# Order and banks of the projections ahead of an attention selection

## The diff under test

Projection of a batch: keys first, into bank 7, and queries second, into bank 6, where queries were first in bank 5 and keys in bank 6. The mean of the keys no longer has a matmul of its own: the sum of x is written as a 376th column of the turned x, so that the key projection yields it as its last column. Stacking two pairs of heads was one step of eight matmuls; it is now two steps of four, the key half and the query half, and score units stand between them. The values of batches 2 and 3 are projected during the first selection, into banks 5 and 4. The score unit of batch 3 that stood before the selection comes after it has begun. The orders of TensorE, ScalarE and VectorE are rewritten for this, up to the start of attention; the rest of them is as before, but for one `s3` of TensorE and VectorE that comes later.

```diff
-KSUM = 400
+LATE_V = 2
...
-    "a0 a0 a0 a0 s0 s0 a0 s0 a0 s0 s0 a1 s0 s0 a1 a1 s0 s0 s0 a1 s0 s0 s1 a1 s1 s1 s1 a2 s1 a1 s1 s1 a2 a2 s1 s1 "
-    "s1 a2 s1 s1 s2 a2 s2 s2 s2 a3 a2 s2 s2 s2 s2 a3 s2 a3 s2 s2 s2 a3 c0 c0 s3 c0 c0 c0 c0 c0 c0 c0 a3 c0 a3 s3 "
-    "c0 c0 f0 f0 c0 f0 s3 f0 f0 s3 f0 f0 f0 s3 f0 f0 f0 s3 f0 f0 f0 s3 f0 f0 f0 f0 f0 s3 f0 f0 f1 s3 c0 f0 f1 s3 "
-    "f0 f0 f1 f1 s3 f0 f1 f1 s3 f0 f0 f0 f1 f1 f1 f1 f1 c1 f1 f1 k0 c1 f1 f1 f1 f1 k0 f1 f1 k0 f1 k0 k0 f1 k0 f2 "
...
+    "a0 a0 a0 a0 a0 s0 s0 a0 s0 a0 s0 s0 a1 s0 a0 s0 a1 s0 s0 a1 s0 a1 s0 a1 s0 s1 s1 a1 s1 a1 s1 s1 a2 s1 a1 s1 "
+    "a2 s1 s1 a2 s1 a2 s1 a2 s1 s2 s2 a2 s2 a2 s2 s2 a3 s2 s2 a3 s2 s2 a3 s2 s2 s2 a3 c0 a3 a3 a3 c0 c0 c0 c0 c0 "
+    "c0 c0 c0 a2 c0 s3 a3 c0 c0 f0 f0 c0 f0 s3 f0 f0 s3 f0 f0 f0 s3 f0 f0 f0 s3 f0 f0 f0 s3 f0 f0 f0 f0 f0 s3 f0 "
+    "f0 f1 s3 c0 f0 f1 s3 f0 f0 f1 f1 s3 f0 f1 f1 s3 f0 f0 s3 f0 f1 f1 f1 f1 f1 c1 f1 f1 k0 c1 f1 f1 f1 f1 k0 f1 "
...
-    "a0 a0 a0 f0 a0 a0 a0 a1 a1 a1 a1 a1 a2 a1 a2 a2 a2 a2 a2 a3 f0 a3 a3 a3 a3 a3 f0 f0 f0 f0 f0 f0 f0 f0 f0 f0 "
+    "a0 a0 a0 f0 a0 a0 a1 a0 a1 a1 a1 a1 a2 a1 a2 a2 a2 a2 a3 a3 f0 a3 a3 a3 a2 a3 f0 f0 f0 f0 f0 f0 f0 f0 f0 f0 "
...
-    "a0 a0 s0 s0 s0 s0 s0 s0 k0 m0 s0 a1 s0 a1 s0 s0 s0 s0 s1 s1 k1 s1 s1 k0 s1 k2 s1 m0 s1 a2 s1 a2 s1 s1 s1 s1 "
-    "s2 m0 s2 s2 s2 s2 s2 s2 s2 s2 a3 k1 s2 a3 k0 s2 s2 s3 k0 c0 c0 c0 c0 c0 k1 c0 c0 c0 k3 k2 c0 c0 k3 c0 c0 c0 "
-    "c0 s3 f0 f0 s3 m0 f0 f0 f0 s3 s3 f0 k2 f0 f0 s3 k3 f0 f0 f0 f0 f0 s3 m0 f0 f0 f0 f0 f0 s3 k1 f0 f0 f0 f1 s3 "
...
+    "a0 a0 s0 s0 s0 s0 s0 s0 k0 m0 s0 s0 a1 s0 a1 s0 s0 s0 s1 s1 k1 s1 s1 k0 s1 k2 s1 m0 s1 s1 a2 s1 a2 s1 s1 s1 "
+    "s2 m0 s2 s2 s2 s2 s2 s2 s2 a3 s2 a3 k1 s2 k0 s2 s2 k0 c0 c0 c0 c0 c0 k1 c0 c0 c0 k3 k2 c0 c0 k3 c0 c0 c0 c0 "
+    "s3 f0 f0 s3 m0 f0 f0 f0 s3 s3 f0 k2 f0 f0 s3 k3 f0 f0 f0 f0 f0 s3 m0 f0 f0 f0 f0 f0 s3 k1 f0 f0 f0 f1 s3 f0 "
...
+        def value_bank(b):
+            return 4 if b == B - 1 else 5
+
...
-                    pe.wait_ge(s_end, 2)
                     pe.wait_ge(s_w0, 16)
                 else:
-                    pe.wait_ge(A["v"], b)
+                    pe.wait_ge(A["stack"], HP * b)
                 pe.wait_ge(A["xT"], b + 1)
-                mm(ps[:, 5, 0:NE], wqkv[:, 0:C], xT[u][:], start=True, stop=True).then_inc(A["q_proj"], 1)
-                mm(ps[:, 4, KSUM:KSUM + 1], wqkv[:, C:2 * C], xsum[:, b:b + 1], start=True, stop=True).then_inc(A["k_mean"], 1)
-                yield
-                if b:
-                    pe.wait_ge(A["stack"], HP * b)
-                mm(ps[:, 6, 0:NE], wqkv[:, C:2 * C], xT[u][:], start=True, stop=True).then_inc(A["k_proj"], 1)
+                mm(ps[:, 7, 0:NE], wqkv[:, C:2 * C], xT[u][:], start=True, stop=True).then_inc(A["k_proj"], 1)
+                yield
+                mm(ps[:, 6, 0:NE], wqkv[:, 0:C], xT[u][:], start=True, stop=True).then_inc(A["q_proj"], 1)
                 yield
                 if b == 0:
                     pe.wait_ge(s_sel, 1)
+                else:
+                    pe.wait_ge(A["v"], min(b, LATE_V))
                 for p0 in (0, 2):
-                    pe.wait_ge(A["q_lo"], b + 1)
-                    pe.wait_ge(A["k_lo"], b + 1)
                     if p0:
                         pe.wait_ge(A["stack"], HP * b + 2)
-                    for k, n in enumerate("qk"):
+                    for k, n in ((1, "k"), (0, "q")):
+                        pe.wait_ge(A[n + "_lo"], b + 1)
                         for part in range(2):
                             for p in (p0, p0 + 1):
                                 rows = slice(2 * DK * p, 2 * DK * p + 2 * DK)
                                 last = mm(ps[:, 4 + 2 * (p % 2) + k, 0:NE], sel[rows, 2 * k + part, :], parts[n][part][rows, :],
                                           start=(part == 0), stop=(part == 1))
-                                if k and part:
+                                if n == "q" and part:
                                     last.then_inc(A["pair"], 1)
-                    yield
-                pe.wait_ge(A["stack"], HP * b + 3)
+                        yield
+                pe.wait_ge(A["stack"], HP * (b if b < LATE_V else B - 1) + 3)
                 for t in range(NT):
-                    last = mm(ps[0:TP, 5, C * t:C * t + C], xT[u][:, TP * t:TP * t + TP], wqkv[:, 2 * C:3 * C], start=True, stop=True)
+                    last = mm(ps[0:TP, value_bank(b), C * t:C * t + C], xT[u][:, TP * t:TP * t + TP], wqkv[:, 2 * C:3 * C], start=True, stop=True)
                 last.then_inc(A["v_proj"], 1)
                 yield
 
...
             def project(b):
                 u = b % 2
                 act.wait_ge(A["x_turned"], b + 1)
-                fn(xT[u][:, 0:N], ps[:, 4, 0:N], ACT.Identity, accum_out=xsum[:, b:b + 1]).then_inc(A["xT"], 1)
+                fn(xT[u][:, 0:N], ps[:, 4, 0:N], ACT.Identity, accum_out=xT[u][:, N:N + 1]).then_inc(A["xT"], 1)
                 yield
                 if b:
                     act.wait_ge(A["pair"], HP * b)
+                act.wait_ge(A["k_proj"], b + 1)
+                fn(kneg[:, b:b + 1], ps[:, 7, N:N + 1], ACT.Copy, scale=-1.0 / N).then_inc(A["kneg"], 1)
+                act.wait_ge(A["kneg"], b + 1)
+                fn(parts["k"][0][:], ps[:, 7, 0:NE], ACT.Identity, bias=kneg[:, b:b + 1]).then_inc(A["k_hi"], 1)
+                yield
                 if b == 0:
                     act.wait_ge(s_w0, 16)
                 act.wait_ge(A["q_proj"], b + 1)
-                fn(parts["q"][0][:], ps[:, 5, 0:NE], ACT.Identity, bias=bqT).then_inc(A["q_hi"], 1)
-                yield
-                act.wait_ge(A["k_mean"], b + 1)
-                fn(kneg[:, b:b + 1], ps[:, 4, KSUM:KSUM + 1], ACT.Copy, scale=-1.0 / N).then_inc(A["kneg"], 1)
-                act.wait_ge(A["kneg"], b + 1)
-                act.wait_ge(A["k_proj"], b + 1)
-                fn(parts["k"][0][:], ps[:, 6, 0:NE], ACT.Identity, bias=kneg[:, b:b + 1]).then_inc(A["k_hi"], 1)
+                fn(parts["q"][0][:], ps[:, 6, 0:NE], ACT.Identity, bias=bqT).then_inc(A["q_hi"], 1)
                 yield
                 if b == 0:
                     act.wait_ge(s_one, 1)
@@ -778,7 +775,7 @@
                 if b == 0:
                     act.wait_ge(s_v, 2 * B)
                 act.wait_ge(A["v_proj"], b + 1)
-                fn(v4[b][0:TP, :, :, 1:1 + DK], ps[0:TP, 5, 0:NT * C].rearrange("p (t h d) -> p t h d", t=NT, h=H), ACT.Copy).then_inc(A["v"], 1)
+                fn(v4[b][0:TP, :, :, 1:1 + DK], ps[0:TP, value_bank(b), 0:NT * C].rearrange("p (t h d) -> p t h d", t=NT, h=H), ACT.Copy).then_inc(A["v"], 1)
                 yield
 
             def attention(b):
...
-                for n, bank, bias in (("q", 5, bqT), ("k", 6, kneg[:, b:b + 1])):
+                for n, bank, bias in (("k", 7, kneg[:, b:b + 1]), ("q", 6, bqT)):
```

More of the change, by code:

```diff
@@ L217, in audio_tower @@
         xT = [sb(f"xT{u}", [128, NE]) for u in range(2)]
-        xsum = sb("xsum", [128, B])
         kneg = sb("kneg", [128, B])
@@ L307, in audio_tower @@
         s_lam_done = sem("s_lambda_scales")
-        s_end = sem("s_zero_columns")
         s_one = sem("s_ones_of_shifts")
@@ L311, in audio_tower @@
         A = {n: sem("A_" + n) for n in
-             "x_turned xT k_mean kneg q_proj k_proj v_proj q_hi k_hi v q_lo k_lo pair stack scores maxed".split()}
+             "x_turned xT kneg q_proj k_proj v_proj q_hi k_hi v q_lo k_lo pair stack scores maxed".split()}
         T = {n: sem("T_" + n) for n in "turned rows chain mask".split()}
@@ L917, in _ @@
             g_.memset(mhalf[:], -0.5).then_inc(s_set, 1)
-            for u in range(2):
-                g_.memset(xT[u][:, N:NE], 0.0).then_inc(s_end, 1)
             for b in range(B):
```

## What the kernel has to compute

```python
qkv = (x @ qkv_w + qkv_b).reshape(B, N, 3, H, dk)        # N = 375, H = 8, dk = 16
q, k, v = (jnp.moveaxis(qkv, (2, 3), (0, 2))[i] for i in range(3))
scores = jnp.einsum('bhnd,bhmd->bhnm', q, k) * scale
M = jnp.max(scores, axis=-1) - jnp.mean(scores, axis=-1)
n_top = max(1, min(int(N * 0.25), N - 1))                # 93 rows of 375
_, top_idx = jax.lax.top_k(M, n_top)
row_sel = zeros(B, H, N).at[..., top_idx].set(True)
attn = jax.nn.softmax(jnp.where(row_sel[..., None], scores, -1e9), axis=-1)
out = jnp.einsum('bhnm,bhmd->bhnd', attn, v)
# then: output projection, norm, GELU layer, norm, conv, pool, ELU, norm,
# distance attention, norm, mixture of 8 experts (top 2), residual
```

## The kernel as it stood

| | |
|---|---|
| time, median of 3 | 299.22 us (297.16 to 299.81) |
| time of the profiled execution | 298.41 us |
| its span on the slowest core | 296.3 us (cores 294.1 to 296.3) |
| TensorE (PE) busy | 262.5 us, 89% |
| VectorE (DVE) busy | 172.6 us, 58% |
| ScalarE (ACT) busy | 154.9 us, 52% |
| granted TensorE clock of the core | 0.87 |
| slices of the clock, tenths, 7.4 us each | 9755555555589799... |

### Profiler output for the unedited kernel

The page is one execution under the profiler, slowest core; times in us unless marked ns, Lnnn a source line. Parts: engine busy times, 40 slices in busy tenths (PEclk is TensorE's granted clock), DMA queues, the critical chain, the costliest instruction groups (busy, mean ns, idle before and its releaser), DMA issues.

```text
span 296.3 us, 4161 instructions; the slowest of 8 cores (294.1 to 296.3 us)
## 1 busy us (share of the span) xinstructions
PE 262.5 (89%) x1434; PEld 182.5 (62%) x1434; DVE 172.6 (58%) x507; ACT 154.9 (52%) x337; POOL 27.9 (9%) x53
## 2 busy tenths in 40 slices
PE   6698898881599997899999899999999999999992
PEld 3454544541344533543554359879979989998991
DVE  0467767569986789788473645483737622541221
ACT  2333324232048585588588566856456556545550
POOL 7050100100000010211020210120100000000000
PEclk9755555555589799999999999999999999999998
DMA  4657900000000000000000004000310040004000
GB/s 105 137 147 276 270 26 1 0 1 2 0 0 0 2 0 0 2 1 0 2 0 0 3 2 104 2 0 0 60 60 3 2 104 15 0 0 107 13 2 14
DMA packets 9820, 10.85 MB, mean 37 GB/s; under 512 B 2068, under 2 KB 6408, under 8 KB 9800
## 3 DMA queue, kind: packets, MB, share of 16 engines
q1 hardware_dynamic: 9800, 10.59, 14.0%
HBM read 10.18 MB, written 0.41 MB: 36 GB/s over the span
## 4 chain that ended last, share of the span: by engine, by line
PE 75%; DVE 10%; ACT 10%; DMA 2%; issue 2%; SPq 0%; ACTq 0%
PE ps L699 14%; PE ps L713 14%; PE ps L487 6%; ACT ex L791 4%; DVE maxes L997 4%; PE ps L598 4%; PE ps L548 4%; PE ps L602 4%; PE ps L467 3%; PE ps L531 3%; PE ps L619 3%; PE ps L474 2%; DMA early<-in_early 2%; PE ps L449 2%; PE ps L454 2%; PE ps L427 2%
## 5 line engine op out<-in xcount | busy, mean ns | idle before, releaser
L895 ACT ACTIVATE moe_hidden<-ps,mb 128x188 f32<-128x188 f32 x128 | 45.6, 414 | 27.2 <-PE ps L699 27.0
L997 DVE TENSOR_REDUCE maxes<-ps 125x2 f32<-125x750 f32 x48 | 43.5, 935 | 23.4 <-PE ps L487 23.4
L699 PE MATMUL ps<-h2nT,mw 128*128 128x188 f32 x256 | 51.5, 325 | 0.0
L713 PE MATMUL ps<-moe_hidden,mw 128*128 128x188 f32 x256 | 50.6, 323 | 0.0
L713 PEld LDWEIGHTS ps<-moe_hidden,mw 128*128 128x128 f32 x256 | 42.2, 190 | 1.3
L791 ACT ACTIVATE ex<-ps 125x750 f32<-125x750 f32 x48 | 36.1, 796 | 13.0 <-PE ps L531 12.5
L699 PEld LDWEIGHTS ps<-h2nT,mw 128*128 128x128 f32 x256 | 41.9, 190 | 0.5 <-issue 0.2
L940 POOL TENSOR_TENSOR rstd<-veps,mhalf 94x2 f32<-94x2 f32 (+1 forms) x20 | 15.2, 758 | 185.9 <-DVE veps L1040 185.9
L1206 DVE TENSOR_TENSOR gated<-ps,gate_bc 128x188 f32<-128x188 f32 x28 | 9.9, 353 | 28.1 <-PE ps L713 28.0
L548 PE MATMUL ps<-ex,v 125*32 125x375 f32 x192 | 20.1, 490 | 0.0
L427 PE MATMUL ps<-ones_f 128*128 128x376 f32 x16 | 9.7, 755 | 10.6 <-DVE choose_work L1013 9.4
(11 more groups left out here) (174 smaller groups left out, 398.9 us busy)
## 6 DMA issues: line engine op xcount, KB each, us to landing
mw<-in_W SPq DMA_DIRECT2D x1, 2048.0 KB
gate_bc<-gate_scratch SPq DMA_DIRECT2D x4, 376.0 KB, 4.9
gate_bc<-gate_scratch SPq DMA_DIRECT2D x4, 282.0 KB, 4.4
x<-in_x SPq DMA_DIRECT2D x4, 187.5 KB
w<-in_ffn_w SPq DMA_DIRECT2D x2, 256.0 KB, 4.1
mask_rows_loaded<-in_consts SPq DMA_DIRECT2D x1, 384.0 KB, 5.8
gate_bc<-gate_scratch SPq DMA_DIRECT2D x4, 94.0 KB, 3.8
out<-h SPq DMA_DIRECT2D x4, 94.0 KB
```

Of the source, the lines that this page charges most:

```text
L699: last = mm(ps[:, ring_bank(done), NB * k:NB * k + NB], mw1[:, e, 128 * f:128 * f + 128], h2nT[b][:], start=True, stop=True)
L713: last = mm(ps[:, output_bank(b, e), 0:NB], mw2[:, e, f, :], mh[e % 2][:, f, :], start=(f == 0), stop=(f == NF - 1))
L895: fn(mh[e % 2][:, f, :], ps[:, ring_bank(2 * done + half), NB * k:NB * k + NB], ACT.Relu, bias=mb1[:, NF * e + f:NF * e + f + 1]).then_inc ...
L997: vv.tensor_reduce(maxes[0:TP, t, b, 2 * p:2 * p + 2], ps[0:TP, bank:bank + 2, 0:N], AX.X, ALU.max).then_inc(A["maxed"], 1)
```

## Timing with the edit

Change in run time: -0.79%.

The changed kernel takes 296.97 us (median of 16 runs), the kernel before 299.08 us in the runs beside it: ratio 0.9921, 95% interval 0.9902 to 0.9941. That is 2.4 us less by the ratio, where 6.2 us were forecast.

What follows compares the result with a forecast made beforehand. TensorE at half clock was taken to set the pace until the selection, and to be mostly busy afterwards; savings of 7.7 us less 1.5 us given back made 6.2 us net, so 293.0 us, range 290.0 to 297.0.

Steps and rivals of the forecast that it cites:

- The gain ahead of the selection: Up to the start of the first selection: five savings were to sum to 7.7 us.
- Stacking in halves: Score stage: half stacks of about 0.8 us with score units between close half of TensorE's 5.95 us gaps, 3.0 us.
- the first batch: First batch, ahead of the selection: overlapping the key half with the query remainder gains perhaps 0.3 us.
- The late values of the third batch: Third batch's value projection, 1.28 us in the chain, moves under the selection where TensorE waits: 1.3 us saved.
- The score unit of the fourth batch: Just before the selection: this unit leaves, only one maximum and the turning of the maxima remain, about 2.4 us saved.
- the mean of the keys as a column: Half-clock stretch before the selection: a matmul of 0.22 us is saved three times, 0.7 us.
- What is given back: Score unit falling into attention (0.94 us of VectorE, a unit of TensorE) and a stack's wait: about 1.5 us lost.
- what is won ahead of the selection should reach the end: After the selection: TensorE is busy 200.72 of 213.14 us with unchanged work, so the earlier gain carries through.

## Review

### Why the direction was right and the size more than double

**The main cause.** 6.2 us were forecast and 2.4 measured; the time, 296.97 us, lies at the upper edge of the stated range. The score stage did become shorter, but three things fell short of the forecast. The first selection starts 5.9 us earlier as the mean of the cores, where 7.7 was forecast. From there to the end the mean core takes 2.1 us more, where 1.5 was forecast. And the time is that of the slowest core: over the runs the mean core gained 3.5 us (295.0 to 291.5), the slowest only 2.4 (297.1 to 294.7), mostly because on single cores the granted TensorE clock falls to half in attention for longer than before. In the two profiled executions this last part is larger, though the falls of the clock cost the mean core the same in both, 1.2 us (from the selection to the end 229.03 us against the 227.85 us of cores without one before, and 231.15 against 229.97 after): in the changed kernel more of it lies on one core. The slowest core of the changed kernel starts its selection 7.0 us earlier than the slowest of the kernel before (60.1 us instead of 67.1) and then takes 5.3 us more (234.5 instead of 229.2), with the clock at half for 17.1 us from 93.5 us on, instead of 3.4 us. 7.0 - 5.3 = 1.7 us, which is the difference of the two spans (296.3 and 294.6).

**The gain ahead of the selection: 7.7 us forecast, 5.9 us measured as the mean of the cores.** The forecast took the one profiled core for all eight: from core 6 before to core 4 after, the slowest of each, the gain is 7.0 us. Three of the eight cores of the kernel before reached the selection at 63.5 to 63.8 us, 3 to 5 us ahead of the rest. They had been granted the full clock in the score stage for two or three stretches, 6.8 to 10.2 us in all, and the other five cores had not; on those three the change brings 3.3 to 3.6 us. Inside the sum, one term was far too large. Stacking in halves was to close half of the 5.95 us of gaps, 3.0 us. With the halves put side by side again the selection starts only 0.9 us later and the time is the same (297.23 us). From the second batch's key projection to the last score unit the stretch is 38.3 us either way: four stacking matmuls alone take 0.92 to 0.97 us, and eight in one go 1.59, and this cost uses up the 0.5 us of gaps that the cut closes. The 0.9 us is won in the first batch, for which the forecast had 0.3. TensorE's gaps did shrink, from 6.5 us to 3.1 even without the cut, so something else in the new order closes most of them. The late values of the third batch were counted at the 1.28 us of their matmuls; with them put back the selection starts 0.6 us later. The score unit of the fourth batch was counted at 2.4 us (the forecast's own figures, 4.26 - 0.95 - 0.80, give 2.5); with it and its half stack put back the selection starts 2.9 us later. If the terms add up, the rest, 5.9 - 0.9 - 0.6 - 2.9 = 1.5 us, is for the mean of the keys as a column and the new order and banks of keys and queries; it was not tried by itself; the forecast had 0.7 for the mean.

**What is given back: 1.5 us forecast, 2.1 us measured.** That the unit pushed into attention costs something there was right. The forecast charged its own work, 0.94 us of VectorE and a unit of TensorE, and a stack's wait, and did not have the wait that it makes at the second selection. Cores whose clock does not fall after the selection need 229.9 to 230.0 us from there to the end in the changed kernel, 227.8 to 227.9 in the kernel before, and 227.9 with the unit put back before the selection. VectorE's maximum of the last unit comes late, and TensorE, next in whose order is the turning of these maxima, waits 1.47 us for it, where it did not wait before. On the three cores whose clock had already fallen, the slowest among them, this wait is 0.21 us or nothing, so there the loss is not two separate sums. A unit moved off one path became the last thing before another.

**The step that failed: "what is won ahead of the selection should reach the end".** It rested on TensorE being busy 200.72 of 213.14 us afterwards at a clock of 0.99, on one core. The clock is no constant of that stretch. In attention it fell to its lower level, 1.2 GHz, on four cores each of the profiled executions before and after, for 3.4, 6.8 or 17.1 us, and cores with such a fall took 1.4 to 4.6 us longer than those without. In that execution of the kernel before, the falls of 6.8 us came on the cores that were early, and hid that they were early. In the changed kernel all cores are early, and the metric takes the one with the worst fall. Over the runs, the fastest core went from 292.9 to 289.4 us and the mean from 295.0 to 291.5, both 3.5 us, but the slowest from 297.1 to 294.7, 2.4 us (25 runs before, 14 after; the mean is an average over them, the others are medians). So this step accounts for about 1.1 of the 3.8 us that are missing over the runs, the gain ahead of the selection for 1.8 and what is given back for 0.6; the remaining 0.3 is the difference between the one profiled execution and the runs. The longest falls are new: 12 of 112 cores of the changed kernel had a mean clock of 0.861 or less, with spans of 294.0 to 296.6 us, and none of 200 of the kernel before; in 8 of 14 runs such a core was the slowest.

**That it is the clock, and that the array's own work bears on it, was shown by adding work.** With 26 extra matmuls of 128 rows and 128 columns ahead of score units in attention no core's clock fell between 80 and 126 us, every core took 236.2 to 236.7 us from the selection to the end, and the slowest core came to within 2.6 us of the fastest instead of 5.0 (medians over the runs). With only ten of them the falls between 93 and 110 us went away and others came behind the filled stretch. The page "TensorE: Matmul & The Clock Gate" of the Trainium skill, in its section on what is actually happening, says that a gate sets the array's clock by how busy the array has lately been; that added matmuls keep the clock up agrees with it. The runs also show that busy time in the profile is not that measure: in the score stage TensorE is busy 36.55 of 38.71 us on the slowest core of the changed kernel and is granted 0.50 throughout. There most of the matmuls use 32 or 48 rows of the array; in the experts' stage, with matmuls of 128 by 128, the same core is granted 1.00 from 200 to 290 us. Which property counts was not separated: no small matmuls were added in place of the full ones.

**What stays open.** What decides which core's clock falls, and for how long, was not tested, but the traces hold a sign. In the changed kernel and in the one with the halves side by side, sixteen cores in all, it goes by how long after the start of the selection the clock rises to full. At 15.0 to 15.1 us there is no fall (five cores); at 13.8 us one of 6.8 us from 101 us on (two); at 16.2 or 16.3 us one of 17.1 us (two); at 16.5 to 17.1 us one of 6.8 us between 93 and 103 us (seven). In the kernel before, the four cores at 13.6 to 14.2 us have none and the four at 15.9 to 16.1 us have one, the late core 6 among them. So the falls go with where the rise of the clock lies in the work, and more closely than with being early. That it causes them is not shown, and the limits are not the same in every kernel: with the unit put back a core at 15.0 us has a fall at 109.5 us. With the 26 matmuls added there is no fall at any of these distances (15.0 to 17.1 us). With the values of batch 2 put back before the selection the mean core was 0.5 us slower (292.0) and the time some 1.6 us shorter (295.26 us, ratio 0.9869, 0.9832 to 0.9906, against 0.9902 to 0.9941 of the change); no fall was longer than 6.8 us in its trace, and none of its 32 cores had a mean clock under 0.873. That fits the reading above, but four runs are few.

### What to carry to other kernels

Before a gain in an early stage is carried to the end, read every core: when it reaches the stage's end, and how long the rest takes. If late cores are quick afterwards and early ones slow, look for something hidden, here the granted clock, that evens them out in that execution; the gain of the profiled core is then not the gain of the slowest. Read the spread from several runs: here one execution had 2.2 us where the median was 4.0. When a piece of work is moved off a path, look in the fixed orders for the next wait on its result; and count a block cut in two at what the halves measure (here 0.92 to 0.97 us each), not at half the block (0.8).

### What was not expected of the hardware

- With full-array matmuls added, the clock stayed up in a stretch ahead of which TensorE is busy 11.60 of 12.00 us without them, on a core whose clock then falls: none of 24 cores in three profiled executions fell to half clock before 110 us. Without them four of eight cores did in the changed kernel, and seven of eight in the one with the halves side by side.
- Four stacking matmuls (32 rows, 376 columns) take 0.92 to 0.97 us at half clock and eight take 1.59 us, so a block costs some 0.3 us beyond its share.
- How long after the start of the selection the clock rose to full, a matter of 13.8 to 17.1 us, sorts sixteen cores of two kernels without exception into those with no fall later, a fall of 6.8 us and one of 17.1 us.
- Moving work away from ahead of a stretch may lengthen the time through the clock: the variant with the values put back, whose average core was slower by 0.5 us, finished some 1.6 us earlier, in the four runs there are.
